# Flamingo gated block on one core: two key units moved into attention, and the first and last weight chunks placed elsewhere

**Profile.** The page is one execution under the profiler, slowest core; times in us unless marked ns, Lnnn a source line. Parts: engine busy times, 40 slices in busy tenths (PEclk is TensorE's granted clock), DMA queues, the critical chain, the costliest instruction groups (busy, mean ns, idle before and its releaser), DMA issues.

```text
span 450.3 us, 5361 instructions
## 1 busy us (share of the span) xinstructions
PE 421.6 (94%) x2008; PEld 331.4 (74%) x2008; DVE 240.1 (53%) x393; ACT 284.7 (63%) x279; POOL 173.9 (39%) x118
## 2 busy tenths in 40 slices
PE   5999888989999999999898998899599899999997
PEld 5999687666777776777676775566488798888875
DVE  3987556536463473544577644721469534533334
ACT  4365969299975678858857848987553479422010
POOL 5022033054961853929637606929044030400000
PEclk9999999989999999999999999999899999999999
DMA  8960102765635757368735448454474247340002
GB/s 278 335 182 6 43 25 70 227 194 111 212 105 165 182 182 181 83 192 251 231 96 204 88 140 226 160 157 167 142 219 148 63 167 256 140 135 6 0 1 93
DMA packets 24906, 65.99 MB, mean 147 GB/s; under 512 B 9392, under 2 KB 9648, under 8 KB 24880
## 3 DMA queue, kind: packets, MB, share of 16 engines
q1 hardware_dynamic: 24880, 65.65, 47.6%
HBM read 53.48 MB, written 12.09 MB: 146 GB/s over the span
## 4 chain that ended last, share of the span: by engine, by line
PE 73%; DVE 10%; DMA 8%; ACT 5%; issue 2%; SPq 1%; DVEq 0%
PE bank L458 15%; PE bank L460 14%; PE bank L459 14%; PE bank L570 14%; PE bank L536 4%; PE bank L556 4%; PE bank L552 4%; DMA den<-oS 4%; PE bank L553 4%; ACT code_in L683 3%; DVE negmax L804 2%; DMA qT_hi<-negmax 2%; DMA wq_raw<-in_wq_t 1%; DVE hT_lo L885 1%; DVE wf L773 1%
## 5 line engine op out<-in xcount | busy, mean ns | idle before, releaser
L683 ACT ACTIVATE code_in<-code_in 128x1536 f32<-128x1536 f32 (+1 forms) x112 | 165.8, 1484 | 1.3
L916 POOL TENSOR_TENSOR scale_in<-code_in,scale_in 128x1536 f32<-128x1536 f32 x14 | 50.1, 3576 | 105.0 <-ACT code_in L683 105.0
L570 PE MATMUL bank<-prob,v 128*97 128x512 f32 x192 | 90.2, 593 | 0.0
L804 DVE TENSOR_REDUCE negmax<-bank 128x1 fp32r<-128x768 f32 x64 | 61.1, 955 | 40.3 <-PE bank L536 40.1
L707 ACT ACTIVATE prob<-bank 128x1024 f32<-128x1024 f32 x48 | 48.8, 1016 | 41.9 <-PE bank L556 41.7
L458 PE MATMUL bank<-xT_hi,wf 128*128 128x256 f32 (+1 forms) x160 | 52.6, 329 | 1.5 <-DVE wf L773 0.9
L536 PEld LDWEIGHTS bank<-kT_hi,qT_hi 96*128 96x128 f32 x128 | 36.8, 313 | 23.0 <-DVE negmax L804 13.4
L536 PE MATMUL bank<-kT_hi,qT_hi 96*128 96x512 f32 (+1 forms) x128 | 45.8, 439 | 7.6 <-DVE negmax L804 6.6
L460 PE MATMUL bank<-xT_hi,wf 128*128 128x256 f32 (+1 forms) x160 | 52.2, 326 | 0.0
L459 PE MATMUL bank<-xT_lo,wf 128*128 128x256 f32 (+1 forms) x160 | 52.0, 325 | 0.0
L570 PEld LDWEIGHTS bank<-prob,v 128*97 128x97 f32 x192 | 29.9, 164 | 28.0 <-issue 26.6
(11 more groups left out here) (102 smaller groups left out, 855.1 us busy)
## 6 DMA issues: line engine op xcount, KB each, us to landing
code_in<-in_codes SPq DMA_DIRECT2D x14, 768.0 KB, 6.6
scale_in<-in_absmax SPq DMA_DIRECT2D x28, 384.0 KB, 5.8
ffn_weights<-scale_in SPq DMA_DIRECT2D x14, 768.0 KB, 4.5
wf_raw<-ffn_weights SPq DMA_DIRECT2D x14, 768.0 KB, 4.9
wq_raw<-in_wq_t SPq DMA_DIRECT2D x24, 256.0 KB, 6.0
wo_raw<-in_wo_t SPq DMA_DIRECT2D x7, 768.0 KB, 7.4
rB<-softmax_sums SPq DMA_DIRECT2D x16, 192.0 KB, 3.4
ctx_raw<-in_ctx_t SPq DMA_DIRECT2D x8, 256.0 KB, 7.0
```

What stands on the lines that cost most here:

```text
L570: mm = pe.matmul(bank[0:HD + 1, 6, :], v[b][:, t, g, :], prob[:, k % RING, a, :], start=t == 0, stop=t == KT - 1)
L683: act.activation(src.bitcast(F32), src if j == 0 else src.bitcast(F32), ACT.Prelu, bias=bias, scale=scale, alpha=alpha).then_inc(bent, 1)
L804: dve.tensor_reduce(negmax[:, n % 2, t:t + 1], bank[:, 4:6, :].rearrange("p a n -> p (a n)")[:, 0:KEYS], AX.X, ALU.max, negate=True).then_ ...
L916: pool.tensor_tensor(scale_in[:, i % 2, :], code_in[:, i % HELD, :].bitcast(F32), scale_in[:, i % 2, :], ALU.mult).then_inc(w_ready, 1)
```

**Starting point.**

| what | value |
|---|---|
| median of 3 runs | 454.97 us (454.72 to 456.22) |
| profiled execution, its own time | 452.04 us |
| span in the profile | 450.3 us |
| PE busy | 421.6 us (94%) |
| DVE, ACT, POOL busy | 240.1, 284.7, 173.9 us |
| one bend step (L683), one multiplication (L916), mean | 1484 ns, 3576 ns |
| mean granted TensorE clock | 0.991 of full speed |

**Reference program.**

```python
def reference(x, ctx, g_xattn, g_ffn, Wq, Wk, Wv, Wo, gate_q, gate_absmax, up_q, up_absmax, down_q, down_absmax):
    # x (2, 256, 512), ctx (2, 512, 512), 16 query heads, 4 key/value heads, head size 96, M = 1792
    x = x + tanh(g_xattn) * attention(layernorm(x), ctx, Wq, Wk, Wv, Wo)
    x = x + tanh(g_ffn) * ffn(layernorm(x), ...)
    return x
# attention: keys and values from concat([ctx, layernorm(x)]), queries from layernorm(x),
#   softmax(q k^T / sqrt(96)) v, then Wo
# ffn: W = NF4_CODE[q] * absmax (one scale for 64 codes) for gate, up and down;
#   (silu(x Wg^T) * (x Wu^T)) Wd^T
```

**Patch.** The units ("kx", 4) and ("kx", 5), keys of the second batch, leave the first stage and become items of attention positions 0 and 1, in bank 6; VectorE then makes both parts of their output. The first `wo` load goes from position 0 to 2. The normalized input `xhat` has two rows of tiles instead of four; the results of the end are written into `wf_raw`. With the room so won and a gap between the buffers of the two batches, chunk 2's place lies wholly over the first batch's keys and values and chunk 3's over the second's keys: chunk 2 is loaded at position 27 (before: 47) and chunk 3 at 38 (before: 47). Chunks 11, 12 and 13 (`DIRECT` is 11) no longer go through HBM: GpSimd multiplies them right into their place. The transposes of the second normalization for batch 0 go from positions 33 and 36 to 39 and 40, and its normalization from one to three positions behind the output item. Bend steps go from 80 to 64 in the attention positions, from 20 to 36 behind them; with two units fewer, those of the first stage come two units sooner.

```diff
-LEAD_UNITS = [("k", 4, 0), ("k", 5, 1), ("vx", 2, 2), ("vx", 3, 3), ("kx", 3, 6), ("kx", 4, 7), ("kx", 5, 2)]
+LEAD_UNITS = [("k", 4, 0), ("k", 5, 1), ("vx", 2, 2), ("vx", 3, 3), ("kx", 3, 6)]
...
+NORM_LATER = (3, 1)
...
-ITEMS += [(33, 1, "x2", 0), (36, 1, "x2", 1), (53, 1, "x2", 2), (53, 2, "x2", 3)]
+ITEMS += [(39, 1, "x2", 0), (40, 1, "x2", 1), (53, 1, "x2", 2), (53, 2, "x2", 3)]
+
+ITEMS += [(0, 1, "kx", 4), (1, 1, "kx", 5)]
...
-ATT_STEPS = [2, 1, 2] * 16 + [1] * AHEAD + [2] * 7
+ATT_STEPS = [1, 1, 2] * 16 + [1] * 4 + [2] * 8 + [4] + [3] * 4
+
+DIRECT = MT - 3
...
-WF_LOAD = [max(DONE_AT[m] + 4, NCH // B + LAG + 1 if m < 2 else NCH - 1 if m < 4 else NCH if m < AHEAD else
-               NCH + LAST_OF[m - AHEAD] + 2) for m in range(MT)]
-WF_SPLIT = [at + 2 if m >= AHEAD else NCH + m - 2 if m >= 2 else NCH - 8 + 3 * m for m, at in enumerate(WF_LOAD)]
-
-WO_LOAD = [0] + [WO_AT[n - 1] + BR for n in range(1, GROUPS - 2)] + [WO_AT[GROUPS - 4] + BR + 1, WO_AT[GROUPS - 3] + BR]
+HALF_KEYS = NCH - NCH // B // 2
+WF_LOAD = [max(DONE_AT[m] + 4, NCH // B + LAG + 1 if m < 3 else HALF_KEYS + 2 if m == 3 else NCH if m < AHEAD else
+               NCH + LAST_OF[m - AHEAD] + 2)
+           for m in range(DIRECT)]
+WF_SPLIT = [at + (1 if at >= NCH + 2 * AHEAD else 2) if m >= AHEAD else NCH + m - 2 if m >= 4 else NCH - 8 + 3 * m
+            for m, at in enumerate(WF_LOAD)]
+WF_SPLIT += [max(DONE_AT[m] + 1, WF_SPLIT[-1] + 1 + m - DIRECT) for m in range(DIRECT, MT)]
+
+WO_LOAD = [2] + [WO_AT[n - 1] + BR for n in range(1, GROUPS - 2)] + [WO_AT[GROUPS - 4] + BR + 1, WO_AT[GROUPS - 3] + BR]
...
-        xhat = sb(fixed, "xhat", [P, RT, D], F32)
+        xhat = sb(fixed, "xhat", [P, BR, D], F32)
...
+            if b == 0:
+                sb(att_kv, "gap", [P, (3 * 2 * FW - KV * (2 * KEYS + KT * (HD + 1)))], F32)
...
         def load_scales(on, i):
-            if i >= 2:
+            if i >= DIRECT + 2:
+                on.wait_ge(w_ready, i - 1)
+            elif i >= 2:
                 on.wait_ge(w_stored[i % 2], 16 * (i // 2))
...
         def load_wf(on, m):
-            if m < 2:
+            if m < 3:
                 on.wait_ge(pv_done, NCH // B)
+            elif m == 3:
+                on.wait_ge(st_done, HALF_KEYS)
             elif m < AHEAD:
-                on.wait_ge(pv_done if m >= 4 else st_done, NCH)
+                on.wait_ge(pv_done if m >= 5 else st_done, NCH)
...
-                        store_chunk(sp, i)
+                        if i < DIRECT:
+                            store_chunk(sp, i)
...
                     if n:
                         pe.wait_ge(o_copied, n)
                     else:
-                        bank_free(6, NU)
+                        pe.wait_ge(item_out, ITEM["kx", B * OC - 1] + 1)
...
                     if j + 1 == KINKS:
                         pool.wait_ge(scale_at[i % 2], 32 * (i // 2 + 1))
                         pool.wait_ge(bent, k + 1)
-                        pool.tensor_tensor(scale_in[:, i % 2, :], code_in[:, i % HELD, :].bitcast(F32),
-                                           scale_in[:, i % 2, :], ALU.mult).then_inc(w_ready, 1)
+                        to = scale_in[:, i % 2, :]
+                        if i >= DIRECT:
+                            pool.wait_ge(y_done, LAST_OF[i - AHEAD] + 1)
+                            to = wf_raw[:, i % AHEAD, 1, :]
+                        pool.tensor_tensor(to, code_in[:, i % HELD, :].bitcast(F32), scale_in[:, i % 2, :], ALU.mult
+                                           ).then_inc(w_ready, 1)
```

More of the change, by code:

```diff
@@ L84 @@
 ITEMS += [(WO_AT[n] + r, 1, "wo", BR * n + r) for n in range(GROUPS) for r in range(BR)]
-ITEMS += [(33, 1, "x2", 0), (36, 1, "x2", 1), (53, 1, "x2", 2), (53, 2, "x2", 3)]
+ITEMS += [(39, 1, "x2", 0), (40, 1, "x2", 1), (53, 1, "x2", 2), (53, 2, "x2", 3)]
+ITEMS += [(0, 1, "kx", 4), (1, 1, "kx", 5)]
 ITEMS.sort()
 ITEM = {item[2:]: n for n, item in enumerate(ITEMS)}
-ITEM_BANK = [6 if item[2:] in (("wo", BR * GROUPS - 1), ("x2", RT - 1)) else 7 for item in ITEMS]
+ITEM_BANK = [6 if item[2:] in (("wo", BR * GROUPS - 1), ("x2", RT - 1)) or item[2] == "kx" else 7 for item in ITEMS]
 AHEAD = 6
@@ L198, in flamingo_block @@
         for b in range(B):
-            kT[b] = [sb(att_kv, f"kT_{s}_{b}", [HD + 1, KV, KEYS], F32R) for s in ("hi", "lo")]
+            kT_parts = sb(att_kv, f"kT_{b}", [HD + 1, KV, 2, KEYS], F32R)
+            kT[b] = [kT_parts[:, :, part, :] for part in range(2)]
             v[b] = sb(att_kv, f"v_{b}", [P, KT, KV, HD + 1], F32)
+            if b == 0:
+                sb(att_kv, "gap", [P, (3 * 2 * FW - KV * (2 * KEYS + KT * (HD + 1)))], F32)
         raw = ExitStack()
+        ctx_raw = sb(raw, "ctx_raw", [P, 2, DC, B * CTX], F32)
         wkv_raw = sb(raw, "wkv_raw", [P, 2, DC, 2 * KV * HD], F32)
-        ctx_raw = sb(raw, "ctx_raw", [P, 2, DC, B * CTX], F32)
         raw.close()
+        ctxT = sb(early, "ctxT", [P, 2, DC, B * CTX], F32R)
         wkv = sb(early, "wkv", [P, 2, DC, 2 * KV * HD], F32R)
-        ctxT = sb(early, "ctxT", [P, 2, DC, B * CTX], F32R)
         early.close()
@@ L309, in cols_of, with out_row @@
             return slice(b[0] * SEQ, (b[-1] + 1) * SEQ)
+        def out_row(r):
+            return wf_raw[:, 2, r // 2, bass.ts(r % 2, D)]
         def up_bank(t):
@@ L334, in load_wo @@
             if n == 0:
-                on.wait_ge(unit_done, NU)
+                on.wait_ge(item_done, ITEM["kx", B * OC - 1] + 1)
             elif n == GROUPS - 2:
@@ L434, in _ @@
                     if k == DONE_AT[i] + 2:
-                        store_chunk(sp, i)
+                        if i < DIRECT:
+                            store_chunk(sp, i)
                         if i + HELD < MT:
                             load_codes(sp, i + HELD)
-                    if k == DONE_AT[i] + 4 and i + 2 < MT:
+                    if k == DONE_AT[i] + (4 if i < DIRECT else 2) and i + 2 < MT:
                         load_scales(sp, i + 2)
@@ L445, in _ @@
                         load_wo(sp, n)
-                for m in range(MT):
+                for m in range(DIRECT):
                     if k == WF_LOAD[m]:
@@ L450, in _ @@
                 sp.wait_ge(res_done, r + 1)
-                sp.dma_start(out[bass.ts(r, P), :], xhat[:, r, :]).then_inc(out_done, 16)
+                sp.dma_start(out[bass.ts(r, P), :], out_row(r)).then_inc(out_done, 16)
             sp.wait_ge(out_done, 16 * RT)
@@ L487, in fill @@
                     for c in range(DC):
-                        mm = pe.transpose(o[:, bass.ts(c, P)], xhat[:, i, bass.ts(c, P)], ident[:, :])
+                        mm = pe.transpose(o[:, bass.ts(c, P)], xhat[:, i % BR, bass.ts(c, P)], ident[:, :])
                 elif kind == "q":
@@ L516, in items @@
                             pe.wait_ge(item_out, before[-1] + 1)
-                        elif ITEM_BANK[n] == 7:
-                            bank_free(7, NU)
-                        else:
+                        else:
+                            bank_free(ITEM_BANK[n], NU)
+                        if ITEM_BANK[n] == 6 and kind != "kx":
                             pe.wait_ge(o_copied, BLOCKS)
@@ L669, in round_wf @@
             def round_wf(m):
-                act.wait_ge(wf_in[m], 16)
+                if m < DIRECT:
+                    act.wait_ge(wf_in[m], 16)
+                else:
+                    act.wait_ge(w_ready, m + 1)
                 act.copy(wf[:, m % AHEAD, 0, :], wf_raw[:, m % AHEAD, 1, :]).then_inc(wf_hi, 1)
@@ L754, in normalize @@
                 for r in range(RT)[sl]:
-                    dve.tensor_scalar(xhat[:, r, :], xres[:, r, :], meanvar[:, r, 0:1], rstd[:, r:r + 1],
+                    dve.tensor_scalar(xhat[:, r % BR, :], xres[:, r, :], meanvar[:, r, 0:1], rstd[:, r:r + 1],
                                       ALU.subtract, ALU.mult).then_inc(xhat_done, 1)
@@ L822, in finish @@
                 dve.wait_ge(y_done, NS + r)
-                dve.scalar_tensor_tensor(out=xhat[:, r, :], in0=bank[:, down_bank(r), :],
+                dve.scalar_tensor_tensor(out=out_row(r), in0=bank[:, down_bank(r), :],
                                          scalar=gate_tanh[:, 1:2], in1=xres[:, r, :], op0=ALU.mult, op1=ALU.add
@@ L840, in _ @@
                 if u == FIRST + 4:
+                    dve.wait_ge(unit_done, UNIT_AT["x", BR - 1] + 1)
                     normalize(slice(BR, RT), 2)
@@ L866, in _ @@
                     group, r = divmod(i, BR)
-                    if kind == "wo" and group % KV == KV - 1 and at + 1 == k:
+                    if kind == "wo" and group % KV == KV - 1 and at + NORM_LATER[group // KV] == k:
                         r += group // KV * BR
@@ L887, in _ @@
                 for m in range(MT):
-                    if k == WF_SPLIT[m] + (m < 2):
+                    if k == WF_SPLIT[m] + (m < 3):
                         rest_of_wf(m)
@@ L903, in _ @@
                 pool.wait_ge(ones_done, B + b)
```

(2 more changed lines are left out.)

**Predicted.** TensorE, busy 421.6 of 450.3 us, was taken as the bound, leaving only idle time and lower clock to win. Terms: 455.0 - 4.5 - 1.5 - 0.9 - 2 + 0.5 + 1.5 = 448.1 us; predicted 448.0, in 444.0 to 452.5 us.

**Effect.** The kernel now needs 2.8% less time.

The kernel after the change takes 442.60 us (median of 4 runs, 440.63 to 443.39), the kernel before, in the runs beside it, 454.85 us (454.41 to 456.22). The ratio is 0.9719 with a 95% interval of 0.9681 to 0.9757: 12.3 us or 2.8% faster. The profiled spans differ by 11.5 us (450.3 and 438.8).

What follows compares the result with a forecast made beforehand.

Steps and rivals of the forecast that it cites:

- The seam: Between attention and feed-forward: loading both chunks long before frees the sums' transfer, 4.5 us off; clock behind it, 1.5 us off.
- The third load at position 27: Attention, position 27: one more load beside two may delay the next row of maxima by 1 to 3 us; counted 1.5 us against.
- The two units: Attention positions 0 and 1: key units keep their matmuls, VectorE gets both halves of their output; 0.5 us against.
- Small waits in attention: Attention: fewer bend steps, fewer GpSimd multiplications and the later normalization shorten small waits for maxima; an estimated 2 us off.
- The last chunks: Last chunk's split: without the way through HBM it comes one position sooner, taking off TensorE's 0.9 us wait.
- no cost of the late bends: Behind attention: the 16 bend steps moved to the end fill idle ScalarE time and should cost nothing.

**Why the direction was right and the size was not.**

The change made the kernel 12.3 us faster (454.85 to 442.60 us); 448.0 us was predicted, in 444.0 to 452.5 us. **The main cause is the order of transfers in SyncE's one queue: small transfers of 2 KB, on which VectorE and TensorE wait, no longer stand right behind transfers of 768 KB.** It has two places. At the seam of attention and feed-forward it gave 7.2 us between the traces, and putting only the two chunk loads back cost 6.4 us. In attention it removed 2.7 us of waits for rows of maxima; putting the old number of bend steps back, which moves the chunks' transfers against the rows, cost 8.5 us, and issuing stores and code loads one position sooner, with ScalarE's work as it is, cost 17.6 us (there SyncE also stood waiting for unfinished chunks, and the run doesn't part that from the order). The second cause is the place of the two key units: with them back in the first stage the kernel took 2.7 us longer, a difference that is not clear of noise in the times, while the traces show its place. These prices, each uncertain by 2 to 3 us, don't add up to the gain: each was measured with the other parts in place, and they lean on each other.

**The seam (predicted -4.5 us of wait and -1.5 us of clock): right.** The prediction took it from the row in which TensorE waits 4.88 us and from a clock of 0.93 behind it. Measured 7.2 us by positions, 6.4 us by putting the loads back. But the clock that came back at the seam and at 91 us was lost again behind a longer wait at 50 us and a new one at 250 us: over the whole profiled span it is 0.991 before and 0.992 after.

By the Trainium skill, "DMA: Bandwidth & Descriptors", section "Two DMAs through the same engine are not ordered", descriptors, the pieces of transfers, of one queue on one DMA engine start in order, though the writes of an earlier one can still be under way when a later one ends. The trace agrees: the sums issued behind two chunk loads kept VectorE waiting 10.5 us before the change, and 4.5 us without them.

**The third load at position 27 (predicted +1.5 us): wrong in sign.** This step failed in its premise. It read the 1.15 us wait for the row behind two loads as the price of the loads, and added a third. But the wait hangs on how long ahead of the row the loads go out, and that on all that SyncE has issued before. Before the change they went out 6.1 us ahead: SyncE first waited 5.0 us until the softmax sums, issued behind two transfers of scales, were back. With 64 steps in attention a chunk takes six positions, as two blocks do, and its store, codes and scales keep the same places against the rows each time; the sums are back in 1.7 us, the three loads go out 8.5 us ahead of the row, and no row is waited for. With the old steps put back the premise comes true: the three loads go out 6.3 us ahead, and the wait is 3.23 us. That the scales hold the sums up is read from the order of issue, and was not tested by itself. The prediction looked at the bend steps as ScalarE's time only, and so counted them as an estimate among small waits.

**The two units (predicted +0.5 us): wrong, the largest error.** The prediction counted the added work of VectorE and saw no gain, since no matmul goes away. But 24 matmuls, 2.8 us of TensorE's work at 0.12 us from one to the next, moved into the first two positions, where TensorE waited for maxima (1.14 and 0.50 us). That by itself won nothing: the exponential of position 2 starts at 79.83 us before and at 79.84 us after, for with the units moved an earlier wait, at 50 us, is 2.35 instead of 0.97 us. What it won stands at 91 us, where TensorE waits for an exponential behind late query weights. SyncE issues these weights behind a row of maxima, and with the units out of the way VectorE has that row's last maximum sooner. Before and after:

```profile
80.75 0.51 SPq L381 DMA_DIRECT2D qT_hi<-negmax  x1
...
82.41 1.45 SPq L324 DMA_DIRECT2D wq_raw<-in_wq_t  x2
```

```profile
78.87 0.51 SPq L404 DMA_DIRECT2D qT_hi<-negmax  x1
...
80.54 1.45 SPq L343 DMA_DIRECT2D wq_raw<-in_wq_t  x2
```

With the units moved alone the weights are issued at 80.88 us, and with the units put back at 82.60 us, so it is the units that move them. ScalarE begins to round them at 86.81 us after the change. Of the kernel before, ScalarE:

```profile
88.31 0.62 ACT L662 CAST wq<-wq_raw 128x512 fp32r<-128x512 f32 x1 [7.45 <-DMA wq_raw<-in_wq_t]
88.84 2.85 ACT L683 ACTIVATE code_in<-code_in 128x1536 f32<-128x1536 f32 x2
91.60 1.00 ACT L707 ACTIVATE prob<-bank 128x1024 f32<-128x1024 f32 x1
```

and TensorE with what that exponential cost it, and the stretch with the clock behind it:

```profile
92.65 0.50 PE L552 MATMUL bank<-qT_lo,kT_hi 96*128 96x512 f32 x1 [1.76 <-ACT prob L707]
```

```profile
90.00:100.00 10.00, 8.24 (x31) 6.15 (x30) 3.33 (x7) 9.97 (x10) 5.94 (x3) 0.83 0.74 218
```

After, the same stretch:

```profile
90.00:100.00 10.00, 9.35 (x48) 6.97 (x48) 4.96 (x10) 9.97 (x10) 5.97 (x3) 1.00 0.77 223
```

The wait of 1.76 us and 1.7 us of clock (0.17 of 10 us), less the 0.65 us that is left of the wait, make 2.8 of the 2.9 us of the front. Both were in the trace before. Half the clock was granted behind the wait at 50 us instead (0.68 over 52 to 54 us), but the exponential of position 0 starts no later for it: at 69.03 us, and at 69.05 us with the old bend steps, where the clock there is full. Yet the units are worth this only in company: moved alone in the kernel before, they brought 0.9 us, inside the interval of no change, because the rows' waits took back what the front had won.

**Small waits in attention (predicted -2 us): right in sum, wrong in reason.** Attention behind the front gained 2.0 us, though the third load's 1.5 us didn't come. The waits for rows (2.7 us) and two waits for maxima (1.33 and 1.73 us) went; a new wait for a maximum of 2.62 us, with half the clock behind it, took the larger part back. The bend steps acted by way of the transfers, not of ScalarE's time: with the bends put back TensorE waited 0.2 us for exponentials and 7.6 us for rows. The later normalization gave nothing: one position behind its item the kernel takes the same (ratio 0.9716 against 0.9719). In the kernel after, VectorE's normalization falls beside GpSimd; the timeline of VectorE, and of GpSimd and TensorE there:

```profile
244.64 3.40 DVE L777 SCALAR_TENSOR_TENSOR newton<-newton,vareps 128x1 f32<-128x1 f32 x1
```

```profile
244.56 3.47 POOL L986 TENSOR_TENSOR wo<-wo_raw,wo 128x1536 fp32r<-128x1536 f32 x1
...
249.86 0.74 PE L560 MATMUL bank<-kT,qT_hi 96*128 96x512 f32 x2 [2.62 <-DVE negmax L831]
```

VectorE's instruction on one column ends when GpSimd's beside it ends (so does the one before it, 1.74 us beside 1.85 us), and TensorE waits 2.62 us, with a clock of 0.72 over the 6 us that follow. At 333 us, with GpSimd idle, the same instruction took 0.16 us.

By the Trainium skill, "SBUF — State Buffer", section "Who interferes with whom", a VectorE instruction with two inputs in SBUF contends with a GpSimd instruction that reads SBUF, for ports that the two share under an exclusive lock. The trace agrees: 3.40 us beside 3.47 us, and both end at 248.0 us.

**The last chunks (predicted -0.9 us, and no cost of the late bends): half.** The 0.89 us wait for the last split is gone, and no late chunk is waited for. But waits of 0.45 and 0.2 us came at the seam's end, and between position 52 and the end of the span 0.6 us were lost. The traces show two places that the prediction didn't have. From position 60 to 66 the kernel after falls back by 0.7 us without a wait: the late matmuls of 512 columns start every 0.233 us there instead of every 0.230 us, at the full clock in both. And from the issue of the output to the end of the span it takes 5.1 instead of 4.5 us. The cause of neither was tested.

By terms between the traces: front -2.9 us (predicted +0.5), attention -2.0 (-0.5), seam -7.2 (-6.0), behind it +0.6 (-0.9), together -11.5 us (-6.9). The timed runs differ by 0.8 us more.

**What to carry to other kernels.**

Where all transfers leave by one queue, list for each small transfer that a critical engine waits for what has been issued ahead of it, over the positions before; a change of any schedule, a compute engine's too, moves those. A stall is priced together with the clock behind it (here 1.8 us of wait cost up to 3.5 us). Follow a stall back along the order of issue before work is moved: the wait at 91 us was shortened by matmuls that had ended at 79 us, through what they let be issued sooner. A part that brings nothing alone may be what another part needs, and a gain in front can be lost at the next wait: compare the starts of the same instructions along both traces.

**What the runs showed of the hardware.**

A transfer of 2 KB took 1.9 us (median of the rows of maxima after the change) with a free queue, and some 10 us behind two loads of 768 KB. Half the clock (1.2 of 2.4 GHz) was granted after some stalls and not after others of the same length: a stall of 2.3 us at about 50 us stands in the kernel after and in the one with the chunk loads put back, and only the first shows a lower clock behind it (0.68 over 52 to 54 us, 1.00 over 48 to 60 us in the other). With the normalization put back, a stall of 3.0 us was followed by the full clock (1.00 over 237 to 250 us); that kernel's profile shows a clock of 1.000 over its whole span. What decides it was not tested.
